# Cross attentions: another order for the division by row sums, the second score half, the next keys and the last output projection

### What is the reference?

```python
Q = (query @ Wq.T + bq).reshape(B, SQ, H, Dh).transpose(0, 2, 1, 3)
K = (key_value @ Wk.T + bk).reshape(B, SKV, H, Dh).transpose(0, 2, 1, 3)
V = (key_value @ Wv.T + bv).reshape(B, SKV, H, Dh).transpose(0, 2, 1, 3)
scores = jnp.einsum('bhqd,bhkd->bhqk', Q, K) / scale
weights = jax.nn.softmax(scores, axis=-1)
attn = jnp.einsum('bhqk,bhkd->bhqd', weights, V)
return attn.transpose(0, 2, 1, 3).reshape(B, SQ, H * Dh) @ Wo.T + bo
...
x = _layernorm(x + _L0_xattn_ref(x, ctx_1024, ...), axis=-1)
...
x = _layernorm(x + _L1_xattn_ref(x, ctx_1024, ctx_1024, mask_BxS2_if1, ...), axis=-1)
```

### Which lines change?

Five parts, all in `cross_attention`. On VectorE `normalize(i-1)` moves from the end of the iteration to the place ahead of the third maximum, and `take_kv(i+2)` moves from there to the end. On TensorE the turns to query rows of batch i-1 move ahead of the second half of the scores, `project_kv(i+2)` moves behind `turn_outputs`, and `turn_max` moves behind `project_output`. In iteration B (8) the turn of batch 6's new x comes behind the output projection of batch 7. ScalarE's order and the order of the two shared banks follow, and VectorE waits for x of batch b-1 before y of batch b is written.

```diff
         def units(i):
             u = [("pv", 2 * (i - 1) + x) for x in range(2)] if valid(i - 1) else []
-            u += [("q", i + 2), ("kv", i + 2)] if valid(i + 2) else []
+            u += [("q", i + 2)] if valid(i + 2) else []
             u += [("tq", 2 * (i - 1) + t) for t in range(TB)] if valid(i - 1) else []
+            if i == B:
+                return u + [("ot", i - 1), ("out", i - 1), ("x", i - 2)]
             u += [("x", i - 2)] if valid(i - 2) else []
             u += [("ot", i - 1)] if valid(i - 1) else []
-            u += [("mt", i + 1)] if valid(i + 1) else []
-            return u + ([("out", i - 1)] if valid(i - 1) else [])
+            u += [("kv", i + 2)] if valid(i + 2) else []
+            u += [("out", i - 1)] if valid(i - 1) else []
+            return u + ([("mt", i + 1)] if valid(i + 1) else [])
...
                 for i in ITERATIONS:
-                    if half and valid(i - 2):
+                    if half and valid(i - 2) and i <= B:
                         round_out(i - 2)
...
                     if valid(i + 2):
                         take_q(i + 2)
-                        if half:
-                            round_kv(i + 2)
                     if valid(i):
                         exponentials(i, 1)
-                    if valid(i - 2):
+                    if valid(i - 2) and i != B:
                         take_xt(i - 2)
                     if valid(i - 1):
                         take_ot(i - 1)
+                    if half and i == B:
+                        round_out(B - 1)
+                    if i == B:
+                        take_xt(i - 2)
+                    if half and valid(i + 2):
+                        round_kv(i + 2)
                     if valid(i + 1):
                         take_max_rows(i + 1)
...
+                        if b:
+                            dve.wait_ge(x_ready, TB * b)
                         nc.vector.tensor_tensor(y[:], out16[:], core.x_of(b), ALU.add).then_inc(y_ready, 1)
                     else:
+                        if b:
+                            dve.wait_ge(x_ready, TB * b)
...
                     if half and valid(i + 2):
                         finish_q(i + 2)
-                    if valid(i + 2):
-                        take_kv(i + 2)
+                    if valid(i - 1):
+                        normalize(i - 1)
                     if valid(i + 1):
                         maximum(i + 1, 2)
                     if valid(i - 2):
                         new_x(i - 2)
                     if valid(i + 1):
                         maximum(i + 1, 3)
                         split_maxima(i + 1)
-                    if valid(i - 1):
-                        normalize(i - 1)
+                    if valid(i + 2):
+                        take_kv(i + 2)
...
                     if valid(i + 1):
                         scores_for_max(i + 1, 2)
-                    if valid(i + 2):
-                        project_kv(i + 2)
+                    if valid(i - 1):
+                        to_queries(2 * (i - 1))
+                        to_queries(2 * (i - 1) + 1)
                     if valid(i):
                         scores(i, 1)
                     if valid(i + 1):
                         scores_for_max(i + 1, 3)
-                    if valid(i - 1):
-                        to_queries(2 * (i - 1))
-                        to_queries(2 * (i - 1) + 1)
-                    if valid(i - 2):
+                    if valid(i - 2) and i != B:
                         turn_x(i - 2)
                     if valid(i - 1):
                         turn_outputs(i - 1)
+                    if valid(i + 2):
+                        project_kv(i + 2)
+                    if valid(i - 1):
+                        project_output(i - 1)
+                    if i == B:
+                        turn_x(i - 2)
                     if valid(i + 1):
                         turn_max(i + 1)
-                    if valid(i - 1):
-                        project_output(i - 1)
```

### What did one profiled run look like?

How to read it: one execution, slowest core, us unless ns; L and a number is a source line. 1 busy time by engine, 2 the same in 40 slices (tenths; PEclk the granted TensorE clock), 3 DMA queues, 4 the chain that set the end, 5 groups by cost and what they waited for, 6 DMA issues and landing times. The chain is left out here.

```text
span 2021.1 us, 35841 instructions
## 1 busy us (share of the span) xinstructions
PE 1584.1 (78%) x13318; PEld 1141.4 (56%) x13338; DVE 931.4 (46%) x2339; ACT 653.2 (32%) x1704; POOL 427.3 (21%) x482
## 2 busy tenths in 40 slices
PE   6999999985888599959940667885488548999985
PEld 3667777763555478724410552444244427999974
DVE  3566666652334355557626214664355251222216
ACT  2434444431333265624410114340244202333320
POOL 2445555531000100022110000111100063111112
PEclk9999999996899699979975878887588758999997
DMA  6771111101000400033421331000100344555533
GB/s 216 230 229 43 43 43 43 43 22 39 1 1 1 141 1 1 1 79 100 111 64 28 88 77 55 1 1 0 46 1 1 123 163 156 181 182 182 182 122 112
DMA packets 134226, 159.40 MB, mean 79 GB/s; under 512 B 55456, under 2 KB 106056, under 8 KB 132776
## 3 DMA queue, kind: packets, MB, share of 16 engines
q1 hardware_dynamic: 130648, 147.73, 24.9%
q0 software_dynamic: 3408, 9.38, 1.3%
HBM read 99.13 MB, written 41.16 MB: 69 GB/s over the span
## 5 line engine op out<-in xcount | busy, mean ns | idle before, releaser
L3059 ACT ACTIVATE eb_hidden<-PS,eb_tile_bias 128x128 f32<-128x128 f32 x312 | 89.2, 368 | 225.9 <-PE PS L3298 225.9
L3298 PEld LDWEIGHTS PS<-eb_xt,eb_up 128*128 128x128 f32 x1248 | 154.1, 195 | 4.8 <-DVE eb_xt L3162 0.9
L3298 PE MATMUL PS<-eb_xt,eb_up 128*128 128x128 f32 x1248 | 154.7, 278 | 0.5 <-DVE eb_xt L3162 0.5
L3309 PE MATMUL PS<-eb_down,eb_hidden 128*128 x624 | 147.4, 379 | 0.0
L474 PE MATMUL PS<-XT,sa_wqk 128*128 128x256 f32 x512 | 130.7, 400 | 13.3 <-DMA sa_wqk<-in_sa_wqk 12.4
L325 ACT ACTIVATE sa_probs<-PS,sa_neg_max 128x128 f32<-128x128 f32 (+1 forms) x256 | 104.1, 422 | 62.1 <-DVE sa_neg_max L385 61.6
L3309 PEld LDWEIGHTS PS<-eb_down,eb_hidden 128*128 128x128 f32 x624 | 112.6, 190 | 12.1
L269 POOL TENSOR_TENSOR sa_swapped<-sa_swapped,sa_sin 128x512 f32<-128x512 f32 x64 | 88.3, 1379 | 131.0 <-DMA sa_swapped<-sa_raw 131.0
L3186 DVE TENSOR_SCALAR eb_yrow<-PS,eb_row_weight 128x256 f32<-128x256 f32 x39 | 18.9, 484 | 208.9 <-PE PS L3309 208.9
L474 PEld LDWEIGHTS PS<-XT,sa_wqk 128*128 128x128 f32 x512 | 94.5, 194 | 35.8 <-DMA sa_wqk<-in_sa_wqk 12.4
L3024 POOL DMA_INDIRECT eb_pairs<-eb_yrow,eb_row_to_i x39 | 37.4, 960 | 243.4 <-DVE eb_yrow L3186 243.4
(11 more groups left out here) (444 smaller groups left out, 3432.0 us busy)
## 6 DMA issues: line engine op xcount, KB each, us to landing
eb_up<-in_eb_up SPq DMA_DIRECT2D x39, 1024.0 KB, 5.6
eb_rows_in<-empty_rows SPq DMA_DIRECT2D x18, 1040.0 KB, 7.3
sa_swapped<-sa_raw SPq DMA_DIRECT2D x256, 64.0 KB, 2.0
mp_shifted<-mixer_v_t SPq DMA_DIRECT2D x32, 256.0 KB, 6.7
eb_down<-in_eb_down SPq DMA_DIRECT2D x8, 1024.0 KB, 16.5
eb_xrow<-eb_rows_in SPq DMA_DIRECT2D x39, 130.0 KB, 4.5
eb_pair<-eb_pairs SPq DMA_DIRECT2D x8, 512.0 KB, 4.2
ea_up<-in_ea_up SPq DMA_DIRECT2D x8, 384.0 KB, 7.5
```

The source lines that it names most:

```text
L3059: nc.scalar.activation(hidden[:, h % 2, m, :], half_banks(h)[:, m, :], ACT.Relu, bias=tile_bias[:, h // 2, n:n + 1])
L3298: last = mm(half_banks(h)[:, m, :], up[:, j % UB, c, (h % 2) * (HB // 2) + m, :], xt[:, j % 2, c, :], start=c == 0, stop=c == KC - 1)
L3309: last = mm(PS[:, 4 + j % 2, a * D:(a + 1) * D], hidden[:, h % 2, m, a * P:(a + 1) * P], down[:, bass.ds(e, 1), (h % 2) * (HB // 2) + m, : ...
```

### How fast was the old version?

| what | value |
|---|---|
| median of 3 runs | 2018.07 us |
| profiled execution, its own time | 2022.79 us |
| its span | 2021.1 us |
| TensorE busy | 1584.1 us (78%) |
| VectorE busy | 931.4 us (46%) |
| ScalarE busy | 653.2 us (32%) |
| first maxima of cross attention 0, first and last start | 478.4 and 628.1 us |
| first maxima of cross attention 1, first and last start | 1439.4 and 1565.1 us |
| granted TensorE clock, mean share of full | 0.871 |

### What happened to the run time?

The kernel now needs 2.9% less time.

| | before | after |
|---|---|---|
| median of 4 runs each | 2018.71 us | 1962.09 us (1960.32 to 1963.72) |
| ratio, 95% interval | | 0.9714 (0.9691 to 0.9737) |
| span of the profiled execution | 2021.1 us | 1958.6 us |
| TensorE busy, matmuls | 1584.1 us, 13318 | 1538.5 us, 13318 |
| mean granted clock, share of full | 0.871 | 0.890 |

The change took 56.6 us away by the medians, 62.5 us between the two profiled executions. Outside the two cross attentions little moved: from the end of the first to the start of the second both traces have some 772 us. TensorE's busy time also fell by 12.1 us outside the two stages, but the length there stayed the same within 1 us.

A forecast was written before the change was run, and what follows sets the result against it. TensorE was taken to set the pace of both cross attentions. Waits gone 33 us plus matmul speed 7 us, less new waits 16 us: net 24, shaded to 22, giving 1996 us, 1982 to 2010 us 8 times in 10.

The forecast's parts named there:

- the waits for the division (9.4 and 10.3 us): Both cross attentions: TensorE's turns of x wait for VectorE's division by the row sums; these waits should go.
- the keys' projection would cover the copy of the turned outputs: Ahead of the output projection: keys' projection fills the copy's time, so most of 4.9 and 4.8 us goes.
- 7 us for the speed of matmuls: Output projection behind the gap: without the gap, half of 1.1 us an iteration gained, about 7 us in 14 iterations.
- the sum of 24 us: Both cross attentions: 33 us of waits and 7 us of matmul speed gained, 16 us of new waits against; net 24.
- 17 in the forecast: TensorE's waits in both stages, net: 33 us taken off against 16 us of new waits, without the matmul speed.
- 33 us off: TensorE waits in both stages: those for the division, the copy of turned outputs and the new x shrink, together 33 us.
- the wait for the last new x: End of each stage: this wait, 3.9 us in the first, should shrink by half, 2 us a stage.
- 16 us of new waits: Keys' projection waits for the copy of x, next first scores for the keys: 1 us an iteration, 16 us together.
- The forecast's way to 2040 us: Late keys and third maximum each hold TensorE about 2 us an iteration, clock drops; 64 us outweigh 40; slower: 0.09.

### Why the forecast of 1996 us was 34 us too high

The main cause of the 56.6 us is that TensorE, which sets the pace of both cross attentions, hardly pauses for VectorE and ScalarE any more: its recorded waits in the two stages fell from 72.7 to 44.8 us, and a steady iteration of the first stage takes 16.91 us instead of 19.97 us at the same clock. It takes both halves of the change. The early division with the early turns to query rows brought 26 us alone; the rest without it, with the keys' projection between the turns of the outputs and the output projection, 24 us. The granted clock is a smaller part: the unchanged kernel with its pauses filled by matmuls nobody reads, every wait kept, gained 16 us (10 to 22).

- **The mechanism was right.** The forecast said that the waits for the division (9.4 and 10.3 us) would go and that the keys' projection would cover the copy of the turned outputs. The first went entirely from the turns of x. The second went from the steady iterations (2.3 and 2.2 us, now nothing and 0.4), but not from the ends of the stages (2.6 and 2.6 us, now 3.4 and 2.7), where the last batches have no keys left to project.
- **The failing step: 7 us for the speed of matmuls.** The forecast took half of 1.1 us an iteration, from the slow output projection alone. TensorE's busy time fell by 33.4 us in the two stages, so this term is 26 of the 37 us that the sum of 24 us lacks against the 61.3 us of idle and busy time in the profiled pair. Filling the pauses of the kernel before shows 16 us of clock; an added pause in the changed kernel, left empty or filled, shows 11 us the other way round. Most of the 0.8 us that an iteration gains at equal clock beyond its recorded waits is busy time too; over 14 iterations that is some 11 us, an estimate from one iteration of the first stage. The few microseconds left of the 33.4 stay open: the clock of the first fill (0.75 to 0.91) and of the second end (0.84 to 0.91) is the likeliest place, and no run isolates them.
- **The failing step: waits that the sum left out.** All TensorE waits of the two stages, without those at their start and for the next stage's loads, fell from 72.7 to 44.8 us, 28 us net, against 17 in the forecast. The other 11 us are mainly the waits for maxima and for their split (in the first stage 5.9 to 2.0 and 4.4 to 0.5 us), which fell by 11.7 us, 10.0 of them in the fills: the stretch of each stage ahead of the steady iterations, which the forecast did not count. With the early division alone the wait for maxima stayed at 5.9 us; with the division late and the keys late it was 2.0 us.
- **Luck in the 17 us.** The waits that the forecast did list came out at 17 us net as well, by two misses that cancel. It took 33 us off, and 23.7 us went: the wait for the copy only fell from 4.9 and 4.8 to 3.4 and 3.1 us, and the wait for the last new x by 0.4 us a stage (3.9 to 3.5 and 5.0 to 4.6 us) instead of 2. It put 16 us of new waits on, and they are 6.9 us. In the first stage the two operations on the keys start at 528.15 us, take 0.98 us and end at 529.13 us, and the next iteration's first scores start at 529.88 us, so they wait for nothing; in the second stage they wait up to 0.8 us, 4.8 us in all. The keys' projection waits 0.3 us for the copy of x, 2.1 us in both.
- **The ends of the stages** became 6.5 and 3.3 us shorter, but 3.6 and 1.0 us of that are an output projection that now runs ahead of the mark at which the end begins. With the early division alone they became 3.2 and 1.8 us shorter, so no run shows a gain of the last batch's new order.
- **The forecast's way to 2040 us** asked for late keys and a late third maximum at 2 us of pause each an iteration. An added pause of 2 us in the changed kernel cost 49 us, more than the 32 us of its length, so a pause would have been that dear; the two pauses did not come.

The Trainium skill ("Perfetto Trace Analysis", section "Matmul Optimizations") asks for matmuls back to back, since the engine scales power with its use. The granted clock of the middles agrees: 0.92 and 0.85 of full speed with the pauses, 1.00 and 0.98 without.

### What carries over to other kernels?

When an engine in program order sets the pace, count every pause in the iteration and ask which wait ends last once the largest is gone: here the pause went from the division to the split of the maxima, then to the copy of the turned outputs, until an independent product was put in that place. A pause can cost more than its recorded wait: here the closing of 2.26 us of recorded waits was worth 3.06 us an iteration at equal clock, and some 2 us more where the slow clock went too (from the first scores of one iteration to those of the next, the other steady iterations before took 21.9 to 22.4 us, the one at full clock 19.97 us). Count the fill and the end of a pipelined stage of eight iterations as well as its steady part.

### What did the runs show of the hardware?

- Pauses of 0.41, 1.60 and 0.53 us in iterations of 20 to 22 us went with a granted clock of 0.92 in the middle of the first stage; matmuls whose result nobody reads, in the last two of them, brought 0.97.
- The sum of the pauses does not tell the clock: in the same stretch one pause of 1.6 us in most iterations, with the division late in the changed kernel, went with 0.93; three of 0.41, 0.41 and 1.02 us, with the early division alone, went with 0.98.
- A float32 matmul of 256 columns that is written once stands in the trace as two of 0.24 us, so a filling of six lasted 2.78 us where 1.4 us was meant.
